# Tokens of v made by transposing the copied v, one block behind, in an attention layer of a four-layer network

## The chip, the cores and the metric

The kernel runs on one core of one Trainium2 chip. The metric is the device time of one launch in microseconds (us), the median of the runs shown. The engines of the core are TensorE (PE; its weight loads are PEld), VectorE (DVE), ScalarE (ACT), GpSimd (POOL) and SyncE (SP), which here only issues DMAs.

## What is computed

Four layers, each added to its own input after a group norm. The change lies in the first, windowed attention with top-4 routing on x of shape (8, 128, 56, 56). Cut to what matters:

```python
x = x + L0(_gn(x), W_qkv, b_qkv, lepe_w, lepe_b, W_o, b_o)

# L0, per image: 49 windows of 8 x 8 pixels, 8 heads of 16 channels
proj = xw @ W_qkv + b_qkv                  # q, k, v: 128 channels each
q_win, k_win = q.mean((2, 3)), k.mean((2, 3))
lepe = depthwise_conv3x3(v_img, lepe_w) + lepe_b
logit = einsum('npc,nqc->npq', q_win * SCALE, k_win)
_, r_idx = top_k(logit, 4)                 # four windows for each window
k_sel, v_sel = k[r_idx], v[r_idx]          # 256 keys and values
attn = softmax(einsum('bmqc,bmkc->bmqk', q_h * SCALE, k_sel))
o = einsum('bmqk,bmkc->bmqc', attn, v_sel)
out = (o + lepe) @ W_o + b_o
```

The weights of one softmax row add up to 1, so a bias that is added to every v comes out of the attention as that bias.

## The kernel before

One launch runs the four layers one after the other (`program` and what it calls). X, the whole activation, stays in SBUF with channels on the partitions. In the first layer a loop over the eight images (n) runs on every engine; the last image is written out once more behind the loop on VectorE and TensorE. An image has two stages. In the first, seven blocks b of 8 rows (448 pixels each, `BLK`) are projected; in the second, 49 windows attend. Order on an engine is the order of the code; between engines only semaphores order the work (`wait_ge` and `then_inc`).

The first stage, block by block. ScalarE normalises the block into xb (two slots, in the memory of PT) in the order window, row, column (L1561). TensorE multiplies it by the three parts of w_qkv into banks 0 to 2 or 4 to 6 by the parity of b: q (L1781), k (L1782), v (L1784; its moving operand is read back in the order of image rows). A fourth group of products (L1789) has the pixels on the output's partitions: the block's 448 pixels in four pieces as weights, w_v as moving operand, into bank 3 or 7. These are the tokens of v, what attention multiplies by later. ScalarE copies q (two copies, for even and odd heads, L1536) and the tokens (L1543, L1545) into vst, which has two slots. VectorE sums xb by windows (L1643), copies k with its bias (L1649) and v with its bias (L1652) into vpad, an image with a border of zeros. SyncE, in one queue, stores the rows of vpad to DRAM (L1419), then the tokens from vst (L1422, L1424); at b = 2 and 3, behind these, it issues three loads each that stack rows of the padded v for the depthwise convolution of blocks 0 and 1 (L1405). ScalarE may write a slot of vst again when its last store has landed (wait on s_vst ahead of L1543).

Then TensorE multiplies the window sums (L1796), waits for all seven copies into vst (s_V), does the depthwise products of block 0 (L1807, into bank 7) and the logits (L1825), and then the depthwise products of block 1. VectorE finds the four largest logits, SyncE brings the positions into one row (L1438), and GpSimd gathers the keys of the first window (L1501), with which the second stage begins. In that stage TensorE turns the probabilities with transposes (L1849).

The bias of v was left out of the tokens; the constant cb adds it, with the bias of the depthwise convolution, behind w_o (L1630, L1635).

Of the kernel before, what the change touches and what calls it, by code (L numbers as in the profile page):

```python
# [28 lines left out]
ALU = mybir.AluOpType  # L29
AXX = mybir.AxisListType.X  # L30

B, C, H, W = 8, 128, 56, 56
HW = H * W
ROWS = 8
BLK = ROWS * W
# [1110 lines left out]
def program(nc, a, out, last_stage=4):  # L1146
    root = ExitStack()
    with root:
# [37 lines left out]
        def passed(e):  # L1186

            e.sem_inc(s_passed, 1)
# [47 lines left out]
        with ExitStack() as c0:  # L1236
# [8 lines left out]
            s_padz = sem("pads_zero")  # L1245
            s_xb = sem("xb_ready")
            s_pq, s_pk, s_pv, s_pV = sem("q_product"), sem("k_product"), sem("v_product"), sem("vtok_product")
            s_q, s_k, s_v, s_V = sem("q_ready"), sem("k_ready"), sem("v_ready"), sem("vtok_ready")
            s_rep = [sem(f"v_rows_stacked{i}") for i in range(2)]
            s_ve, s_vi = sem("v_edges_stored"), [sem("v_rows_stored_even"), sem("v_rows_stored_odd")]  # L1250
            s_vst = [sem("v_stored_even"), sem("v_stored_odd")]
# [43 lines left out]
            Pr = sb("Pr", [C, 2, PAIRS, KEYS])  # L1295
            PT = sb("PT", [C, 2, PAIRS * 2 * C])

            xb = PT[:, 0, 0:2 * BLK].rearrange("p (s k) -> p s k", s=2)
            nmx = sb("nmx", [C, 2, PAIRS])
            den = sb("den", [C, 2, PAIRS])  # L1300
# [78 lines left out]
            with nc.Block() as block:  # L1379
# [95 lines left out]
                @block.gpsimd  # L1475
                def _(pool):
                    zero_border(pool, vpad[:].unsqueeze(1), s_padz)
                    for sm in (s_lp, s_xb, s_V, s_tk, s_kg, s_S, s_O, s_T, s_ev, s_nP, s_ex, s_o, s_Tc, s_mx):
                        pool.sem_inc(sm, 1)
                    pool.sem_inc(s_O, 2)  # L1480
                    pool.sem_inc(s_S, PAIRS - 1)
                    pool.sem_inc(s_pV, 2)
                    for k in range(2):
                        pool.sem_inc(s_vi[k], 16)
                    pool.sem_inc(s_vst[0], 16)
                    pool.sem_inc(s_vst[1], 16)
                    pool.sem_inc(s_row, 16)
                    pool.wait_ge(s_cst, 4)
                    with pool.Fori(0, B) as n:

                        pool.wait_ge(s_row, n * 16 + 32)
                        pool.wait_ge(s_q, n * NBLK + NBLK)
                        pool.wait_ge(s_k, n * NBLK + NBLK)
                        passed(pool)

                        def window(w, par):

                            pool.wait_ge(s_S, (n * P2 + w) * PAIRS)
                            passed(pool)
                            for r, i in enumerate(routes(pool, w)):  # L1500
                                ins = pool.tensor_copy(kg[:, par, r * W2:(r + 1) * W2], kT[:, bass.ds(i * W2, W2)])  # L1501
                            ins.then_inc(s_kg, 1)

                        def norm_first(w, par):

                            for i, pairs in enumerate((slice(0, 2), slice(2, 3))):
                                pool.wait_ge(s_rd, (n * P2 + w) * 2 + i + 1)
                                passed(pool)
                                k = pairs.stop - pairs.start  # L1510
                                pool.tensor_tensor(Pr[:, par, pairs, :], Pr[:, par, pairs, :],  # L1511
                                                   rden[:, par, pairs].unsqueeze(2).to_broadcast([C, k, KEYS]), ALU.mult)\
                                    .then_inc(s_nF, 1)

                        window(0, 0)
                        window(1, 1)
                        with pool.Fori(0, (P2 - 3) // 2) as k:
                            window(k * 2 + 2, 0)
                            norm_first(k * 2, 0)
                            window(k * 2 + 3, 1)  # L1520
                            norm_first(k * 2 + 1, 1)
                        window(P2 - 1, 0)
                        norm_first(P2 - 3, 0)
                        norm_first(P2 - 2, 1)
                        norm_first(P2 - 1, 0)
                    pool.wait_ge(s_S, (B * P2 + 1) * PAIRS)

                @block.scalar
                def _(act):
                    def evac_act(act, n, b):  # L1530
                        par = b % 2
                        act.wait_ge(s_pq, n * NBLK + b + 1)

                        act.wait_ge(s_S, n * P2 * PAIRS + PAIRS)
                        for i in range(2):
                            ins = act.activation(qT[:, b * NWIN:(b + 1) * NWIN, i * W2:(i + 1) * W2],  # L1536
                                                 bank[4 * par][:, 0:BLK].rearrange("p (w k) -> p w k", k=W2), ACT.Identity,
                                                 bias=bq[:, i:i + 1], scale=eoq[:, i:i + 1])
                        ins.then_inc(s_q, 1)
                        act.wait_ge(s_pV, n * NBLK + b + 3)  # L1540

                        act.wait_ge(s_vst[par], n * (STORED * (4 - par)) + STORED * (b // 2) + 16)
                        act.activation(vst[:, par, 0:3, :], bank[4 * par + 3][:, 0:384].rearrange("p (i c) -> p i c", c=C),  # L1543
                                       ACT.Copy)
                        act.activation(vst[0:64, par, 3, :], bank[4 * par + 3][0:64, 384:512], ACT.Copy).then_inc(s_V, 1)  # L1545
# [4 lines left out]
                    with act.Fori(0, B) as n:  # L1550
# [1 line left out]
                        act.wait_ge(s_id, n * IN_DVE + IN_DVE)  # L1552

                        act.wait_ge(s_O, n * P2 + 3)
                        for b in range(NBLK):

                            act.wait_ge(s_pV, n * NBLK + b + 1)
                            if b >= 2:
                                act.wait_ge(s_qs, n * NBLK + b - 1)
                            xw = xblk(n, b).rearrange("p (r w c) -> p w r c", r=ROWS, c=WIN)  # L1560
                            act.activation(xb[:, b % 2, :].rearrange("p (w r c) -> p w r c", r=ROWS, c=WIN), xw,  # L1561
                                           ACT.Identity, bias=Bb[:, bass.ds(n, 1)], scale=A[:, bass.ds(n, 1)])\
                                .then_inc(s_xb, 1)
                            if b >= 1:
                                evac_act(act, n, b - 1)
                        evac_act(act, n, NBLK - 1)

                        def exps(w, par):

# [47 lines left out]
                def _(dve):  # L1617
# [9 lines left out]
                                      lw[:].unsqueeze(2).to_broadcast([STACK, 3 * STRIPS, STRIP]), ALU.mult).then_inc(s_cst, 1)  # L1627
                    dve.wait_ge(s_cst, 1)
                    dve.tensor_scalar(bq[:], eoq[:], vec[:, 5:6], None, ALU.mult).then_inc(s_bq, 1)
                    dve.tensor_tensor(cb[:, 0:1], vec[:, 2:3], vec[:, 3:4], ALU.add).then_inc(s_cst, 1)  # L1630
                    input_mean(dve, 0)
                    input_var(dve, 0)
                    input_scale(dve, 0)
# [5 lines left out]
                    def image(n, more):  # L1639
                        for b in range(NBLK):  # L1640
# [6 lines left out]
                            if b == 0:  # L1647
# [1 line left out]
                            dve.tensor_scalar(kT[:, b * BLK:(b + 1) * BLK], bank[4 * par + 1][:, 0:BLK], vec[:, 1:2],  # L1649
                                              None, ALU.add).then_inc(s_k, 1)  # L1650
                            dve.wait_ge(s_pv, n * NBLK + b + 1)
                            dve.tensor_scalar(vpad[:, 1 + b * ROWS:1 + (b + 1) * ROWS, 1:1 + W],  # L1652
                                              bank[4 * par + 2][:, 0:BLK].rearrange("p (r c) -> p r c", c=W),
                                              vec[:, 2:3], None, ALU.add).then_inc(s_v, 1)
                        for i, sums in enumerate((qs, ks)):
                            dve.wait_ge(s_wp, n * 2 + 2)
                            dve.tensor_scalar(sums[:], bank[0][:, i * P2:(i + 1) * P2], b64[:, i:i + 1], None, ALU.add)\
# [96 lines left out]
                def _(pe):  # L1754
# [6 lines left out]
                    pe.wait_ge(s_padz, BORDERS)  # L1761

                    def image(n, more):
                        for b in range(NBLK):

                            if b == 0:
# [4 lines left out]
                                pe.wait_ge(s_ev, n * NBLK + 1)  # L1771
                            par = b % 2
                            xs = xb[:, par, :]
                            bq, bk, bv, bV = bank[4 * par:4 * par + 4]
                            pe.wait_ge(s_xb, n * NBLK + b + 2)
                            if b >= 2:
                                pe.wait_ge(s_q, n * NBLK + b - 1)
                                pe.wait_ge(s_k, n * NBLK + b - 1)
                                pe.wait_ge(s_v, n * NBLK + b - 1)
                                pe.wait_ge(s_V, n * NBLK + b)  # L1780
                            pe.matmul(bq[:, 0:BLK], w_qkv[:, 0:C], xs, start=True, stop=True).then_inc(s_pq, 1)  # L1781
                            pe.matmul(bk[:, 0:BLK], w_qkv[:, C:2 * C], xs, start=True, stop=True).then_inc(s_pk, 1)  # L1782

                            pe.matmul(bv[:, 0:BLK], w_qkv[:, 2 * C:3 * C],  # L1784
                                      xs.rearrange("p (w r c) -> p r w c", r=ROWS, c=WIN), start=True, stop=True)\
                                .then_inc(s_pv, 1)
                            for i in range(4):
                                m = 128 if i < 3 else 64
                                ins = pe.matmul(bV[0:m, i * C:(i + 1) * C], xs[:, i * 128:i * 128 + m],  # L1789
                                                w_qkv[:, 2 * C:3 * C], start=True, stop=True)  # L1790
                            ins.then_inc(s_pV, 1)

                        pe.wait_ge(s_qs, (n + 1) * NBLK)
                        pe.wait_ge(s_q, n * NBLK + NBLK)
# [1 line left out]
                            pe.matmul(bank[0][:, i * P2:(i + 1) * P2], w_qkv[:, i * C:(i + 1) * C], xsum[:],  # L1796
                                      start=True, stop=True).then_inc(s_wp, 1)
                        pe.wait_ge(s_V, n * NBLK + NBLK + 1)
                        pe.wait_ge(s_v, n * NBLK + NBLK)

                        def lepe(b, dx, to):

# [180 lines left out]
```

## Time and profile before

| what | us |
|---|---|
| median of 3 runs | 3834.01 |
| lowest and highest run | 3832.49, 3836.28 |
| the profiled execution | 3842.81 |
| its span | 3841.1 |
| TensorE busy in the span | 3509.6 |
| VectorE busy | 2425.3 |
| ScalarE busy | 2142.1 |
| GpSimd busy | 1751.5 |

The page and the views come from the one profiled execution; its times count from the start of the span. Busy times are summed over the whole span, so they don't say which engine holds up a stage.
### The profile page before, as it was taken

What the parts mean: (1) busy time and instruction counts of PE and PEld (TensorE: products, weight loads), DVE (VectorE), ACT (ScalarE), POOL (GpSimd) and SP (SyncE); (2) the same over time, 40 slices, a digit from 0 to 9 for tenths busy, and PEclk for the clock granted to TensorE, in tenths of its full rate; (3) what the DMA queues carried; (4) which work ended last, traced back from release to release, by engine and by line L of the source; (5) the groups of instructions that cost most, each with busy time, mean ns of one, the idle gap of its engine ahead of it and who ended that gap; (6) DMA issues with size and microseconds to landing.
All of it is one profiled execution on the core that took longest, in us unless ns stands there. A gap on an engine that the chain in (4) does not pass through costs nothing. (4 is left out here: it accounts for less than half of the span.)

```text
span 3841.1 us, 106844 instructions
## 1 busy us (share of the span) xinstructions
PE 3509.6 (91%) x30518; PEld 2926.3 (76%) x30518; DVE 2425.3 (63%) x6251; ACT 2142.1 (56%) x5921; POOL 1751.5 (46%) x2967
## 2 busy tenths in 40 slices
PE   6989888888989898969999999999999969979999
PEld 3555555555545555549999999999999969979998
DVE  4868687786868686873333333333333349988998
ACT  4868788787868787864443333333333324435554
POOL 2737465574737373750002333333334436646665
PEclk9999999999999999989999999999999989989999
DMA  6222321313232322211110000000001110000000
GB/s 213 66 90 76 91 75 60 100 47 113 56 103 63 96 71 89 79 65 44 49 49 23 0 0 0 0 0 0 0 0 61 60 31 1 1 14 34 34 34 34
DMA packets 202873, 194.34 MB, mean 51 GB/s; under 512 B 35744, under 2 KB 191136, under 8 KB 199456
## 3 DMA queue, kind: packets, MB, share of 16 engines
q1 hardware_dynamic: 171168, 177.15, 14.7%
q10 hardware_dynamic: 31360, 12.87, 1.2%
q8 instruction: 183, 3.00, 0.3%
q14 instruction: 162, 1.33, 0.1%
HBM read 123.30 MB, written 66.58 MB: 49 GB/s over the span
## 5 line engine op out<-in xcount | busy, mean ns | idle before, releaser
L196 PE MATMUL bank<-h,w_hh 128*128 128x128 f32 x8032 | 933.8, 275 | 0.0
L196 PEld LDWEIGHTS bank<-h,w_hh 128*128 128x128 f32 x8032 | 917.0, 192 | 0.0
L1574 ACT ACTIVATE Pr<-bank,nmx 128x256 f32<-128x256 f32 x1568 | 722.3, 473 | 189.1 <-DVE nmx L1673 185.1
L241 ACT ACTIVATE h<-bank,bg 128x128 f32<-128x128 f32 x1008 | 370.2, 367 | 818.3 <-PE bank L196 818.2
L1511 POOL TENSOR_TENSOR Pr<-Pr,rden 128x512 f32<-128x512 f32 (+1 forms) x784 | 661.3, 855 | 180.1 <-DVE rden L1733 133.7
L1673 DVE TENSOR_REDUCE nmx<-bank 128x1 f32<-128x256 f32 x1568 | 553.7, 414 | 98.5 <-PE bank L1836 94.6
L1501 POOL COPY kg<-kT 128x64 f32 x1568 | 305.5, 238 | 547.5 <-DMA row<-ix 309.2
L287 DVE SCALAR_TENSOR_TENSOR inp<-bank,b_in,tz 128x256 f32<-128x256 f32 x196 | 85.8, 479 | 697.7 <-ACT tz L224 697.7
L1836 PE MATMUL bank<-kg,qT 32*128 32x256 f32 x3136 | 411.9, 440 | 31.1 <-POOL kg L1501 22.3
L1583 ACT ACTIVATE PT<-bank 128x512 f32<-128x512 f32 x784 | 428.7, 610 | 18.5 <-PE bank L1849 18.5
L1849 PE MATMUL bank<-ident,Pr 128*128 128x128 f32 x3136 | 438.3, 284 | 0.0
L260 POOL CAST h_hi<-h 128x512 fp32r<-128x512 f32 x196 | 119.9, 612 | 685.2 <-ACT h L241 685.2
L1849 PEld LDWEIGHTS bank<-ident,Pr 128*128 128x128 f32 x3136 | 344.0, 143 | 82.1 <-issue 72.7
L1836 PEld LDWEIGHTS bank<-kg,qT 32*128 32x128 f32 x3136 | 216.6, 188 | 226.2 <-ACT Pr L1574 156.0
L1861 PE MATMUL bank<-PT,vg 128*32 128x128 f32 x6272 | 263.8, 279 | 133.2 <-ACT PT L1583 128.8
L1861 PEld LDWEIGHTS bank<-PT,vg 128*32 128x32 f32 x6272 | 164.0, 109 | 280.7 <-issue 173.7
L960 POOL TENSOR_TENSOR v_ring<-points,v_ring 128x896 fp32r<-128x896 f32 x128 | 270.4, 2135 | 177.2 <-ACT v_ring L991 177.2
L1574 ACT ACTIVATION_READ_ACCUMULATOR Pr<-bank,nmx 128x1 f32 x1568 | 317.8, 203 | 0.0
L661 PE MATMUL bank<-v_ring,u_hi 128*128 128x392 f32 x768 | 266.8, 347 | 27.7 <-POOL v_ring L960 27.7
L263 POOL TENSOR_TENSOR h_lo<-h,h_hi 128x512 fp32r<-128x512 f32 x196 | 251.8, 1285 | 35.2 <-POOL h_hi L260 35.2
L662 PE MATMUL bank<-v_ring,u_hi 128*128 128x392 f32 x768 | 262.7, 342 | 0.0
L663 PE MATMUL bank<-v_ring,u_lo 128*128 128x392 f32 x768 | 261.9, 341 | 0.0
(261 smaller groups left out, 6421.1 us busy)
## 6 DMA issues: line engine op xcount, KB each, us to landing
v_rows<-v_padded SPq DMA_DIRECT2D x168, 232.0 KB, 3.3
vg<-v_windows SPq DMA_DIRECT2D x1176, 32.0 KB, 2.1
first_gates<-gate_sums SPq DMA_DIRECT2D x28, 512.0 KB, 2.6
gate_sums<-first_gates SPq DMA_DIRECT2D x28, 512.0 KB, 3.5
v_padded<-vpad SPq DMA_DIRECT2D x56, 232.0 KB, 2.4
X<-in_x SPq DMA_DIRECT2D x8, 1568.0 KB, 15.0
vg<-v_windows ACTq DMA_DIRECT2D x392, 32.0 KB, 2.2
x_backup<-X SPq DMA_DIRECT2D x8, 1568.0 KB, 6.0
```

The source lines that it names most:

```text
L196: ins = pe.matmul(bank[m][:, tt * COLS:(tt + 1) * COLS], w_hh[:, k, m * 128:(m + 1) * 128], prev[:, k, :], start=False, stop=(k == NH - 1) ...
L241: act.activation(h[:, 2 * q + tt, m, :], bank[m][:, tt * COLS:(tt + 1) * COLS], ACT.Tanh, bias=bg[:, 0, m:m + 1]).then_inc(s_h, 1)
L661: pe.matmul(ps, w[0], x[0], start=first, stop=False)
L960: pool.tensor_tensor(halves(v[:, q % 3, 1], h), halves(pts, h), halves(v[:, q % 3, 0], h).bitcast(F32), ALU.subtract).then_inc(s_lo, 1)
L1501: ins = pool.tensor_copy(kg[:, par, r * W2:(r + 1) * W2], kT[:, bass.ds(i * W2, W2)])
L1511: pool.tensor_tensor(Pr[:, par, pairs, :], Pr[:, par, pairs, :], rden[:, par, pairs].unsqueeze(2).to_broadcast([C, k, KEYS]), ALU.mult)\
L1574: act.activation(Pr[:, par, j, :], bank[j][:, 0:KEYS], ACT.Exp, bias=nmx[:, par, j:j + 1], accum_out=den[:, par, j:j + 1])\
L1583: act.activation(PT[:, par, i * 512:(i + 1) * 512], bank[4 + i][:], ACT.Copy)\
L1673: dve.tensor_reduce(nmx[:, par, j:j + 1], bank[j][:, 0:KEYS], AXX, ALU.max, negate=True)\
L1836: pe.matmul(bank[j][:, 0:KEYS], qT[32 * j:32 * j + 32, w, :], kg[32 * j:32 * j + 32, par, :], start=True, stop=True).then_inc(s_S, 1)
L1849: ins = pe.transpose(bank[4 + j // 2][:, (j % 2 * 2 + c) * C:(j % 2 * 2 + c + 1) * C], Pr[:, par, j, c * C:(c + 1) * C], ident[:])
L1861: ins = pe.matmul(bank[6][32 * j:32 * j + 32, 0:C], vg[:, slot, c, 32 * j:32 * j + 32], PT[:, par, (2 * j + c) * C:(2 * j + c + 1) * C], s ...
```

## The change

The second set of products for the tokens goes. VectorE now copies v with its bias, in the order of windows, into a new tile vw (two slots, in the memory of Pr), and TensorE transposes it in four pieces into the same banks. This function, `tokens(b)`, runs one block behind: after the three products of block b come the transposes of block b - 1, and those of block 6 behind the loop. GpSimd copies vw into vpad, which puts the rows in image order; SyncE's store of the rows waits for that copy (s_v), and a new semaphore s_vw tells that vw is ready. On ScalarE the copy of the tokens becomes a function of its own, one block behind the copy of q, and normalising runs two blocks ahead. The tokens hold the bias of v now, and cb no longer does.

```diff
+            s_vw = sem("v_ready")
+            vw = Pr[:, 0].rearrange("p j k -> p (j k)")[:, 0:2 * BLK].rearrange("p (s k) -> p s k", s=2)
@@ GpSimd, at the head of each image
+                        for b in range(NBLK):
+                            pool.wait_ge(s_vw, n * NBLK + b + 1)
+                            passed(pool)
+                            pool.tensor_copy(vpad[:, 1 + b * ROWS:1 + (b + 1) * ROWS, 1:1 + W]
+                                             .rearrange("p r (w c) -> p w r c", c=WIN),
+                                             vw[:, b % 2, :].rearrange("p (w r c) -> p w r c", r=ROWS, c=WIN)).then_inc(s_v, 1)
@@ ScalarE
-                        for b in range(NBLK):
-
-                            act.wait_ge(s_pV, n * NBLK + b + 1)
+                        def normed(b):
                             if b >= 2:
+                                act.wait_ge(s_pv, n * NBLK + b - 1)
                                 act.wait_ge(s_qs, n * NBLK + b - 1)
...
+                        normed(0)
+                        normed(1)
+                        for b in range(NBLK):
+                            evac_act(act, n, b)
                             if b >= 1:
-                                evac_act(act, n, b - 1)
-                        evac_act(act, n, NBLK - 1)
+                                evac_tokens(act, n, b - 1)
+                            if b + 2 < NBLK:
+                                normed(b + 2)
+                        evac_tokens(act, n, NBLK - 1)
@@ VectorE
-                    dve.tensor_tensor(cb[:, 0:1], vec[:, 2:3], vec[:, 3:4], ALU.add).then_inc(s_cst, 1)
+                    dve.tensor_copy(cb[:, 0:1], vec[:, 3:4]).then_inc(s_cst, 1)
...
-                            dve.tensor_scalar(vpad[:, 1 + b * ROWS:1 + (b + 1) * ROWS, 1:1 + W],
-                                              bank[4 * par + 2][:, 0:BLK].rearrange("p (r c) -> p r c", c=W),
-                                              vec[:, 2:3], None, ALU.add).then_inc(s_v, 1)
+                            if b >= 2:
+                                dve.wait_ge(s_pV, n * NBLK + b + 1)
+                                dve.wait_ge(s_v, n * NBLK + b - 1)
+                            dve.tensor_scalar(vw[:, par, :], bank[4 * par + 2][:, 0:BLK], vec[:, 2:3], None, ALU.add)\
+                                .then_inc(s_vw, 1)
@@ TensorE
+                        def tokens(b):
+
+                            pe.wait_ge(s_vw, n * NBLK + b + 1)
+                            if b >= 2:
+                                pe.wait_ge(s_V, n * NBLK + b)
+                            for i in range(4):
+                                m = 128 if i < 3 else 64
+                                ins = pe.transpose(bank[4 * (b % 2) + 3][0:m, i * C:(i + 1) * C],
+                                                   vw[:, b % 2, i * 128:i * 128 + m], ident[:])
+                            ins.then_inc(s_pV, 1)
...
-                                pe.wait_ge(s_v, n * NBLK + b - 1)
-                                pe.wait_ge(s_V, n * NBLK + b)
+                                pe.wait_ge(s_vw, n * NBLK + b - 1)
...
-                            pe.matmul(bv[:, 0:BLK], w_qkv[:, 2 * C:3 * C],
-                                      xs.rearrange("p (w r c) -> p r w c", r=ROWS, c=WIN), start=True, stop=True)\
-                                .then_inc(s_pv, 1)
-                            for i in range(4):
-                                m = 128 if i < 3 else 64
-                                ins = pe.matmul(bV[0:m, i * C:(i + 1) * C], xs[:, i * 128:i * 128 + m],
-                                                w_qkv[:, 2 * C:3 * C], start=True, stop=True)
-                            ins.then_inc(s_pV, 1)
+                            pe.matmul(bv[:, 0:BLK], w_qkv[:, 2 * C:3 * C], xs, start=True, stop=True).then_inc(s_pv, 1)
+                            if b >= 1:
+                                tokens(b - 1)
+                        tokens(NBLK - 1)
...
                         pe.wait_ge(s_V, n * NBLK + NBLK + 1)
-                        pe.wait_ge(s_v, n * NBLK + NBLK)
+                        pe.wait_ge(s_vw, n * NBLK + NBLK)
```

## Rows read from the trace of the kernel before

**Rows 1.** The page: the span.

```profile
span 3841.1 us, 106844 instructions
```

**Rows 2.** Timeline of TensorE: starts of blocks, second image, then fifth image.

```profile
239.17 1.86 PE L1781 MATMUL bank<-PT,w_qkv 128*128 128x448 f32 x2 [2.88 <-ACT PT L1561]
...
245.59 1.02 PE L1781 MATMUL bank<-PT,w_qkv 128*128 128x448 f32 x2
...
869.21 1.86 PE L1781 MATMUL bank<-PT,w_qkv 128*128 128x448 f32 x2 [2.88 <-ACT PT L1561]
...
874.71 1.02 PE L1781 MATMUL bank<-PT,w_qkv 128*128 128x448 f32 x2
...
881.67 1.02 PE L1781 MATMUL bank<-PT,w_qkv 128*128 128x448 f32 x2
...
884.03 1.19 PE L1789 MATMUL bank<-w_qkv,PT 128*128 128x128 f32 x8
885.15 1.02 PE L1781 MATMUL bank<-PT,w_qkv 128*128 128x448 f32 x2
...
895.60 0.65 PE L1796 MATMUL bank<-window_sum,w_qkv 128*128 128x49 f32 x4
...
897.51 2.46 PE L1807 MATMUL bank<-v_rows,w_tap 96*32 96x448 f32 x24 [1.27 <-ACT vst L1545]
```

**Rows 3.** Timeline of ScalarE, fifth image: tokens of block 2, of block 6.

```profile
882.24 0.26 ACT L1545 ACTIVATE vst<-bank 64x128 f32<-64x128 f32 x1
...
896.72 0.49 ACT L1543 ACTIVATE vst<-bank 128x384 f32<-128x384 f32 x1 [2.21 <-DMA v_windows<-vst]
```

**Rows 4.** Waits over the span: us in total, times, longest us.

```profile
ACT vst L1543 <- DMA v_windows<-vst: 22.0, 7, 9.8
...
PE bank L1807 <- ACT vst L1545: 7.1, 8, 1.5
```

**Rows 5.** A stretch: busy time by engine, granted clock, DMA share, GB/s.

```profile
886.00:895.00 9.00, 9.00 (x38) 5.43 (x37) 4.79 (x8) 6.37 (x12) 0.00 (x0) 1.00 1.04 276
```

**Rows 6.** Timeline of SyncE, fifth image: stores and stacking loads.

```profile
882.75 0.39 SPq L1422 DMA_DIRECT2D v_windows<-vst  x1
...
884.04 1.39 SPq L1405 DMA_DIRECT2D v_rows<-v_padded  x3
...
890.92 0.50 SPq L1424 DMA_DIRECT2D v_windows<-vst  x1
```

**Rows 7.** Timeline of GpSimd, fifth image: the first gather of keys.

```profile
904.53 0.76 POOL L1501 COPY kg<-kT 128x64 f32 x4 [43.63 <-DMA row<-ix]
```

**Rows 8.** Timeline of TensorE in the attention stage: eight transposes.

```profile
940.98 1.09 PE L1849 MATMUL bank<-ident,Pr 128*128 128x128 f32 x8
941.91 0.54 PE L1818 MATMUL bank<-oT,w_o 128*128 128x448 f32 x1
```

**Rows 9.** Timeline of VectorE at the start of the fifth image.

```profile
874.71 0.62 DVE L1643 TENSOR_REDUCE window_sum<-PT 128x7 f32<-128x448 f32 x1 [5.64 <-issue]
...
875.83 0.68 DVE L1652 TENSOR_SCALAR vpad<-bank,vec 128x448 f32<-128x448 f32 x1
```

**Rows 10.** Groups by line and form: GpSimd; busy us, mean ns of one.

```profile
L960 POOL TENSOR_TENSOR v_ring<-points,v_ring 128x896 fp32r<-128x896 f32 x128 | 270.4, 2135 | 177.2 <-ACT v_ring L991 177.2
...
L260 POOL CAST h_hi<-h 128x512 fp32r<-128x512 f32 x196 | 119.9, 612 | 685.2 <-ACT h L241 685.2
```

**Rows 11.** Timeline of TensorE, sixth image: first depthwise products.

```profile
1108.51 4.16 PE L1807 MATMUL bank<-v_rows,w_tap 96*32 96x448 f32 x24 [1.46 <-ACT vst L1545]
```

**Rows 12.** Four more stretches, columns as in rows 5.

```profile
869.20:873.20 4.00, 3.99 (x6) 1.94 (x7) 0.00 (x0) 1.95 (x3) 0.00 (x0) 0.50 0.81 328
...
907.50:917.60 10.10, 9.59 (x60) 6.39 (x62) 6.28 (x21) 7.01 (x25) 6.65 (x15) 0.50 0.23 61
1119.10:1125.90 6.80, 5.85 (x29) 4.18 (x33) 4.55 (x16) 4.95 (x18) 4.84 (x12) 0.50 0.19 47
940.90:941.90 1.00, 1.00 (x15) 0.92 (x9) 0.90 (x5) 1.00 (x5) 0.76 (x4) 1.00 0.15 41
```

More of the change, by code:

```diff
@@ L1247, in program @@
             s_pq, s_pk, s_pv, s_pV = sem("q_product"), sem("k_product"), sem("v_product"), sem("vtok_product")
-            s_q, s_k, s_v, s_V = sem("q_ready"), sem("k_ready"), sem("v_ready"), sem("vtok_ready")
+            s_q, s_k, s_v, s_V = sem("q_ready"), sem("k_ready"), sem("v_padded_ready"), sem("vtok_ready")
+            s_vw = sem("v_ready")
             s_rep = [sem(f"v_rows_stacked{i}") for i in range(2)]
@@ L1539, in evac_act, with evac_tokens @@
                         ins.then_inc(s_q, 1)
+                    def evac_tokens(act, n, b):
+                        par = b % 2
                         act.wait_ge(s_pV, n * NBLK + b + 3)
@@ L1773, in image @@
                             xs = xb[:, par, :]
-                            bq, bk, bv, bV = bank[4 * par:4 * par + 4]
+                            bq, bk, bv = bank[4 * par:4 * par + 3]
                             pe.wait_ge(s_xb, n * NBLK + b + 2)
```

## The prediction

> **What bounds the kernel now.** I read the page first [rows 1]. The change touches only the stage that projects an image into q, k and v, which comes once in each of the eight images, so the averages over the whole span say little. I went on to TensorE's timeline of that stage in the fifth image (first product at 869.21), then to the other engines' and SyncE's timelines of the same stretch, and last to the waits.
>
> TensorE paces the seven blocks. From block 3 to block 4 is 885.15 - 881.67 = 3.48 us, and the eight token products (four products, each in two passes) are the 885.15 - 884.03 = 1.12 us at its end [rows 2]. But what follows the blocks waits for something else. After the window sums (895.60) TensorE idles 1.27 us before the first depthwise product at L1807, until ScalarE has copied the tokens of block 6 into vst [rows 2]. ScalarE itself stood idle 2.21 us for a DMA: vst has two slots, and the slot of block 6 is free only when the store of block 4 has landed [rows 3]. Over the run that wait has 7 cases, 22.0 us, and TensorE waits for vst at L1807 eight times, once an image [rows 4]. The landing is late because the DMA engines are full: busy share 1.04 from 886 to 895 [rows 5]. What fills them are the stacking loads of depthwise rows, three for block 0 from 884.04 and three for block 1. SyncE issues these, in its one queue, only behind the token store of block 2 (882.75), which waits for the vst copy that ends at 882.24 + 0.26 = 882.50; the last store of block 4 follows at 890.92 [rows 3, 6]. So the stage ends by this chain: tokens of block 2, store, stacking loads, store of block 4, vst of block 6, depthwise product, logits, routes, first gather on GpSimd at 904.53, released by the DMA of the routes [rows 7]. Nothing in it gets shorter when TensorE's blocks do; it gets later when the tokens of block 2 do.
>
> **The change part by part.** *Token products become transposes.* Four pieces instead of eight. Eight transposes of the same shape take 941.91 - 940.98 = 0.93 us from their start to the next product's [rows 8], so four take 0.47. A block becomes 3.48 - 1.12 + 0.47 = 2.83 us: 0.65 saved a block. ScalarE's own work per block (normalise, two q copies, two vst copies) is unchanged, and it idles about 1 us per block before vst now; cover is enough.
>
> *One block behind.* In block b TensorE now does q, k, v of b (2.36 us) and then the tokens of b-1. Fifth image: block 0 takes 874.71 - 869.21 = 5.50 [rows 2], without tokens 4.38, so block 1 starts at 873.59 and its three products end at 875.95. The tokens of block 0 need the copy vw(0), made by VectorE; it starts the image late (5.64 us of issue, then xsum, k), and its third step starts at 875.83 and takes 0.68 [rows 9], so vw(0) is ready at 876.51. Tokens of block 0 run 876.57 to 877.04, and block 2 starts there, 1.15 earlier than now (874.71 + 3.48 = 878.19). The tokens of block 2 end two shortened blocks later, at 877.04 + 2 x 2.83 = 882.70; today they end at 881.67. So they come 1.03 us later. In the second image block 0 is slower (245.59 - 239.17 = 6.42 [rows 2]), the spared tokens are worth more there: block 1 would start at 243.55, half its speed until about 245.3, its products end near 246.8, block 2 starts at 247.3 instead of 249.07, and the tokens of block 2 come 0.38 later. Between 0.38 and 1.03 I take 0.5 for seven images, because more images begin like the second than like the fifth, and two of them are today hardly held by the DMA. The first image is held by its input loads, 0 there. Sum: 7 x 0.5 = 3.5 us, passed on unchanged through SyncE's queue, as its distance from the first stacking load to the last store of block 4 (6.88 us [rows 6]) and the full DMA engines stay.
>
> *GpSimd writes the padded v.* Not in the trace. Bounds for a 128x448 copy: the 128x512 cast takes 0.61 us, the 128x896 two-input operation 2.14 [rows 10]; I take 0.6, since one input is nearest to the cast. SyncE's store of the rows of block 2 would come behind the token store of block 1, some 2 us after vw(2) is ready, so up to about 2 us it hides; at the upper bound it still does. GpSimd has been idle 43.63 us before its first gather [rows 7], nothing is queued behind. Beyond 2.2 us every rows store would slip by the excess.
>
> *VectorE* writes a plain tile in place of the bordered one, same size, 0.68. Its new waits (copy of b-2 taken, tokens of b-2 done) are for events a block old; behind it only the next window sums queue. *Bias in the tokens* changes one small constant: nothing.
>
> *TensorE's idle time before the depthwise product.* This is the larger term. With the shorter blocks, block 6 starts at 877.04 + 4 x 2.83 = 888.36, its tokens wait for vw(6) and end at 892.1, and the window sums are done by 892.8. The depthwise product starts at 897.51 + 1.03 = 898.54: 5.7 us idle instead of 1.27. What the trace shows of such gaps: after 1.27 us the product took 2.46 us, after 1.46 us in the sixth image it took 4.16 [rows 2, 11], as it would if most of it ran at the lower of the two clock levels, 1.2 in place of 2.4 GHz. After the 2.88 us before the fifth image's first product [rows 2] TensorE worked at granted 0.50, the lower level, for at least 4.0 us [rows 12]. So I expect the low level at L1807 in every image. Price: 4.16 - 2.46 = 1.70 at least, 2.46 if all 24 passes run at half speed; I take 2.2, since after that restart the 0.50 lasted 4.0 us of the 4.9 that the passes then take [rows 12]. Logits and routes follow directly, so it is all on the path. The first and the sixth image pay about 1.7 today, 0.5 more for these: 6 x 2.2 + 2 x 0.5 = 14.2 us.
>
> A rule speaks against transposes as such. Eight of them at 940.98 ran in a stretch at granted clock 1.00, at 0.93 / 8 = 0.116 us each [rows 8, 12]. The Trainium skill (TensorE: Matmul & The Clock Gate, Part 4: PE-mode transpose) says the full clock does not engage for transposes. By the row four cost 0.47 us, by the rule twice that, 0.94, and a block would still be shorter than today; the row decides. What it would mean for the clock of the products beside them is a rival below.
>
> **Sum.** 3.5 + 14.2 = 17.7 us. The profiled execution took 3842.8 us (span 3841.1), 8.8 above the median of 3834.0 of the three timed runs; the same stage is in both, so I add to each: profile 3860, median **3852**. Bounds: low end, lag 0, clock 6 x 1.7, less what comes back where attention begins. There the low clock held 10.1 us in the fifth image and 6.8 in the sixth, whose depthwise product had been slow [rows 12]; at half speed that is up to 1.65 us an image, say for five images 8: 3834 + 10 - 8 = 3836. High end: lag 7 x 1.03 = 7.2, clock 6 x 2.46 + 2 x 0.8 = 16.4: 3858, and a few more if the first image's tail slips.
>
> **The rivals.**
> - *Faster: the store keeps ahead of the blocks.* If the stacking loads no longer saturate the DMA (the fifth image's 1.04) and the store of block 4 lands as early as TensorE's window sums move, the image ends with TensorE: 892.1 + vst 0.65 instead of 897.51, less what is bounded by landing; even half of the 4 us gives 2 us x 8 = 16: 3818. Against it: at 2.83 us a block SyncE still reaches that store only behind six loads. It decides from the point where the store of block 4 lands before 892. Chance 0.11.
> - *The lag alone.* The clock holds over the gap, or the low stretch at attention's start shortens by as much. Then 3834 + 3.5 = 3838, no measurable change. For it: 1.27 us passed without a fall; against: it did not hold over 1.46 us, nor over 2.88 [rows 2, 11, 12]. Chance 0.14.
> - *The blocks do not get shorter* (ScalarE, or VectorE's late copy, paces them at 3.48) while the tokens still come a block late: tokens of block 2 at 1.15 + 2.36 - 0.5, some 2 us later than now, x 8 = 16, with the clock on top 3862 to 3870. ScalarE's busy time per block, 6.37 in 9.00 us [rows 5] or 2.5 per block of 3.48, leaves only 0.3 us. Chance 0.09.
> - *The clock falls inside the blocks.* Six blocks at half speed, 5.66 instead of 2.83 us, are 13 us over today's an image, 100 in all: 3930. The rule of the Trainium skill named above would do this. Against: the stretch with transposes at 1.00 [rows 12]. Chance 0.03.
>
> **How the numbers follow.** Forecast 0.63 at 3852, rivals 0.11, 0.14, 0.09 and 0.03. The range 3835 to 3866 takes in the forecast with its bounds, most of the lag alone and half of the third rival, about 0.8. About 0.2%, 7.7 us, is what a measurement of this kernel can tell from no change: slower is the forecast without its lowest part, the third and the fourth rival, 0.73; same the lag alone and that lowest part, 0.16; faster 0.11.
>
> **What the changed profile would show.** TensorE's blocks start 2.83 us apart, transposes in 0.47 us; vst of block 2 ends 0.4 to 1.0 us later from the image's first product, and with it the first stacking load; ScalarE's wait for the DMA before the last vst grows from 2.2 to some 5 us; TensorE idles 5 to 6 us before L1807's counterpart, whose 24 passes take 4.2 to 4.9 us at granted 0.50. I am wrong if that product still starts with TensorE's window sums, if it takes 2.5 us after the gap, or if GpSimd's copy takes over 2.2 us and SyncE waits for it.

## The result, and the profile after

| what | before | after |
|---|---|---|
| median of the timed runs, us | 3832.92 (3828.75 to 3836.28) | 3849.36 (3847.26 to 3851.79) |
| the profiled execution, us | 3842.81 | 3851.79 |
| ratio to before | | 1.0044, interval 1.0031 to 1.0057 |

The change makes the kernel 0.44% slower, some 16 us, although TensorE's blocks became shorter. The page of after gives its span first; that of before is [rows 1].

```profile
span 3850.0 us, 106644 instructions
```

TensorE's timeline of the fifth image, as in [rows 2]. The first product is at 873.87, so 4.66 us are to be taken off to compare with before (869.21).

```profile
873.87 1.86 PE L1810 MATMUL bank<-PT,w_qkv 128*128 128x448 f32 x2 [2.80 <-ACT PT L1571]
...
878.16 0.92 PE L1810 MATMUL bank<-PT,w_qkv 128*128 128x448 f32 x2
...
881.34 0.66 PE L1790 MATMUL bank<-ident,Pr 128*128 128x128 f32 x4 [0.76 <-DVE Pr L1672]
881.83 0.92 PE L1810 MATMUL bank<-PT,w_qkv 128*128 128x448 f32 x2
...
884.09 0.60 PE L1790 MATMUL bank<-ident,Pr 128*128 128x128 f32 x4
884.53 0.92 PE L1810 MATMUL bank<-PT,w_qkv 128*128 128x448 f32 x2
...
895.81 0.66 PE L1790 MATMUL bank<-ident,Pr 128*128 128x128 f32 x4 [0.34 <-DVE Pr L1672]
896.30 0.54 PE L1821 MATMUL bank<-window_sum,w_qkv 128*128 128x49 f32 x4
901.70 4.71 PE L1832 MATMUL bank<-v_rows,w_tap 96*32 96x448 f32 x24 [4.86 <-ACT vst L1556]
906.34 0.40 PE L1850 MATMUL bank<-ks,qs 128*49 128x49 f32 x2
```

The blocks are 884.53 - 881.83 = 2.70 us apart, before 3.48; four transposes take 884.53 - 884.09 = 0.44 us to the next product. The window sums stand 22.43 us after the first product, before 26.39. Then comes the bracket that matters: 4.86 us idle, ended by ScalarE's copy into vst. After it the same 24 passes take 4.71 us, before 2.46.

ScalarE's timeline shows the same stretch from the other side, as in [rows 3]: tokens of block 2, of block 5 and of block 6.

```profile
887.89 0.26 ACT L1556 ACTIVATE vst<-bank 64x128 f32<-64x128 f32 x1
...
897.02 0.49 ACT L1554 ACTIVATE vst<-bank 128x384 f32<-128x384 f32 x1 [2.12 <-DMA v_windows<-vst]
...
900.91 0.49 ACT L1554 ACTIVATE vst<-bank 128x384 f32<-128x384 f32 x1 [3.25 <-DMA v_windows<-vst]
```

The waits over the span, as in [rows 4]. ScalarE's wait for the stores has gone from 7 times and 22.0 us to 17 times and 52.9 us, TensorE's wait for vst from 7.1 to 40.2 us.

```profile
ACT vst L1554 <- DMA v_windows<-vst: 52.9, 17, 8.6
...
PE bank L1832 <- ACT vst L1556: 40.2, 8, 5.6
```

SyncE's queue, as in [rows 6]: the first stacking loads 15.81 us after the first product (before 14.83), the last store of block 4 at 22.96 (before 21.71), and far behind it the row of positions.

```profile
889.68 1.38 SPq L1407 DMA_DIRECT2D v_rows<-v_padded  x3
...
896.83 0.50 SPq L1426 DMA_DIRECT2D v_windows<-vst  x1
...
908.23 0.90 SPq L1440 DMA_DIRECT2D row<-ix  x1
```

Four stretches, columns as in [rows 5, 12] (the granted clock is the column behind the five engines): blocks, the depthwise products, the logits and what follows, the start of attention.

```profile
889.70:895.00 5.30, 5.30 (x22) 2.97 (x21) 3.77 (x6) 4.82 (x10) 1.22 (x2) 1.00 0.89 226
...
901.70:906.20 4.50, 4.50 (x24) 1.01 (x24) 0.00 (x0) 0.00 (x0) 0.00 (x0) 0.50 0.22 61
906.40:910.60 4.20, 4.20 (x28) 1.18 (x26) 0.68 (x4) 0.54 (x1) 0.00 (x0) 0.50 0.01 0
910.90:922.00 11.10, 9.38 (x57) 6.12 (x54) 6.54 (x21) 7.24 (x27) 7.37 (x25) 0.50 0.20 54
```

The blocks, transposes among them, run at 1.00; from the gap on, all is at 0.50. GpSimd and VectorE, as in [rows 7, 9]: the padded copy of block 6, the first gather, and VectorE's first block.

```profile
895.92 0.61 POOL L1496 COPY vpad<-Pr 128x448 f32<-128x448 f32 x1 [2.08 <-DVE Pr L1672]
910.98 0.77 POOL L1509 COPY kg<-kT 128x64 f32 x4 [14.45 <-DMA row<-ix]
```

```profile
879.48 0.62 DVE L1660 TENSOR_REDUCE window_sum<-PT 128x7 f32<-128x448 f32 x1 [5.69 <-issue]
...
880.61 0.68 DVE L1672 TENSOR_SCALAR Pr<-bank,vec 128x448 f32<-128x448 f32 x1
```

The same rows in all eight images of the two profiled executions, summed:

| part of an image, sum of eight, us | before | after | difference |
|---|---|---|---|
| first product to first depthwise product | 236.96 | 231.43 | -5.5 |
| first depthwise product to logits | 22.53 | 37.11 | +14.6 |
| logits to first gather | 37.13 | 37.21 | +0.1 |
| first gather to the next image (seven) | 1218.20 | 1220.15 | +2.0 |
| start of the first image; tail of the last | 19.20; 202.98 | 18.60; 201.22 | -0.6; -1.8 |

That makes +8.7, which is the difference between the two traces at the first recurrent product (1737.0 and 1745.7); behind it they agree to 0.3 us. The profiled execution of before took 9.9 us more than its median, that of after 2.4, so 7.5 us of the timed 16.4 are not in this pair of traces. Which part the timed runs of before do faster can't be seen.

### The profile page after: what moved, and what is told of

The parts are those of the page before. It is cut to its first block and busy times, and to the rows that moved or that the text cites. A ratio compares the mean times of both kernels' runs of the same rounds, so it can differ in the third digit from the quotient of the medians.

```text
span 3850.0 us, 106644 instructions
## 1 busy us (share of the span) xinstructions
PE 3493.2 (91%) x30294; PEld 2896.1 (75%) x30294; DVE 2427.2 (63%) x6251; ACT 2140.6 (56%) x5921; POOL 1777.6 (46%) x3023
```

## The experiments

My theory: the image's first stage ends by the chain of stores, so shorter blocks only lengthen TensorE's wait, and the wait puts TensorE on its lower clock level. The rival: the stage is late by the lag of a block that the change adds (tokens, copy and stores one block behind), and the clock has little part in it. Ratios are to the kernel before, which was run anew beside each group of runs: its median is 3838.91 us beside e1 to e4, 3831.49 beside the repeat and e6 to e8, and 3835.88 beside e9 and e10. So a difference between ratios of two groups is less sure than one within a group.

**The changed kernel once more**, beside e6, e7 and e8. No edit.

> The changed kernel itself, beside the other three on one chip, so that they can be compared with it directly. First measured at 1.0044 of the kernel before. Expected 1.003 to 1.006, with the depthwise product at 4.64 us in every image.

1.0042 (1.0029 to 1.0056). From the first depthwise product to the logits it is 4.64 us in six images, and 4.16 and 4.60 in the first and last. It repeats.

**Work in the gap (e1).** Six products that nobody reads, between the window sums and the wait for vst.

```diff
+                        for i in range(6):
+                            pe.matmul(bank[4][:, 0:3 * C], w_qkv[:, 0:C], w_qkv[:], start=True, stop=True)
                         pe.wait_ge(s_V, n * NBLK + NBLK + 1)
```

> The changed kernel with six products of 384 columns put into TensorE's idle stretch between the window sums and the first depthwise product; their output is never read. Theory (low clock at the depthwise product): the granted clock stays at 1.00 over the gap, the 24 passes take 2.5 us and not 4.7, so about 2.2 us an image come back, 8 x 2.2 = 18 us: 3831 against 3849 for the change, a ratio to the kernel before of about 1.000. Rival (the lag of the tokens costs the time, whatever the clock): the fill is hidden in the gap and changes nothing, 3849, ratio 1.004.

0.9983 (0.9974 to 0.9991). TensorE's timeline of the fifth image (first product at 861.86), and two stretches with columns as above:

```profile
884.25 0.54 PE L1821 MATMUL bank<-window_sum,w_qkv 128*128 128x49 f32 x4
884.63 4.10 PE L1824 MATMUL bank<-w_qkv 128*128 128x384 f32 x12
889.57 1.33 PE L1834 MATMUL bank<-v_rows,w_tap 96*32 96x448 f32 x12 [0.84 <-ACT vst L1556]
```

```profile
889.60:892.20 2.60, 2.60 (x28) 0.85 (x29) 0.00 (x0) 0.04 (x1) 0.00 (x0) 1.00 0.35 101
897.40:904.00 6.60, 5.50 (x24) 3.88 (x24) 3.74 (x12) 3.85 (x16) 4.25 (x15) 0.50 0.15 41
```

The depthwise product starts no earlier, 889.57 - 861.86 = 27.71 us after the first product against 27.83 in after. But it runs at 1.00, and from it to the logits it is 2.39 us in all eight images, against 4.64. Useless work alone takes the kernel from 1.0044 to 0.9983, some 23 us by the ratios and 18.8 by the medians of the two (3849.36 and 3830.57, run apart), by either more than the whole 16 us that the change lost. In the two traces the stretch from the depthwise product to the logits gives 18.0 us of it (37.11 and 19.14 in all images). The gap costs the clock, and the clock costs the time. The rival could not have given this: the lag is still in this kernel.

**Without the wait, in after (e2) and in before (e3).** The depthwise products read stacked rows, not vst; the wait for all seven copies keeps order for the attention behind them. Six are waited for there, the seventh ahead of the first scores.

```diff
-                        pe.wait_ge(s_V, n * NBLK + NBLK + 1)
+                        pe.wait_ge(s_V, n * NBLK + NBLK)
...
+                        pe.wait_ge(s_V, n * NBLK + NBLK + 1)
                         scores(0, 0)
```

> The changed kernel; the first depthwise product waits for the tokens of blocks 0 to 5 only (its bank 7 was used by block 5 last), and the wait for those of block 6 stands ahead of the first scores. Theory (the chain over the store of block 4 and vst of block 6 holds the depthwise product): it starts at 24 us after the image's first product instead of 28, at the high clock, logits 6 us earlier; the routes then wait in SyncE's queue behind the token store of block 6 and come about 5 us earlier: 8 x 5 = 40 us, 3809, ratio 0.994. Rival (the depthwise product waits for its stacked rows or for DMA in general): start unchanged near 28, 3849.

0.9949 (0.9936 to 0.9962).

> The kernel before with the same earlier depthwise product. Theory: TensorE's own blocks end at 27 to 28 us there, so only the 0.2 to 1.3 us of waiting go, and the two slow products: 8 x 0.8 = 6 us, 3827, ratio 0.998. If the shorter blocks of the change are worth something once the wait is gone, this one stays some 15 to 20 us slower than the changed kernel with the same edit. Rival (the change costs time by itself, in transposes or GpSimd's copy): it is the faster of the two.

0.9974 (0.9963 to 0.9985). The medians of e2 and e3 are 3819.45 and 3830.05: the changed kernel is ahead, as the theory had it, but by 10.6 us and not by 15 to 20. In after the depthwise product moved from 27.8 to 23.8 us after the first product (mean of images two to eight), in before from 28.4 to 27.7. In e2 its 24 passes take 2.46 us again, so the logits come 6.3 us earlier than in after. SyncE's queue of e2 in the third image (first product at 442.99) shows why only 4.6 of these arrive at the first gather:

```profile
470.74 0.40 SPq L1424 DMA_DIRECT2D v_windows<-vst  x1
471.34 0.50 SPq L1426 DMA_DIRECT2D v_windows<-vst  x1
472.34 0.91 SPq L1440 DMA_DIRECT2D row<-ix  x1
```

The logits start at 469.01, but the row of positions stands in the queue behind the token store of block 6, which still waits for vst. So from the logits to the first gather it is 6.31 us, in after 4.65 (means of eight images). The chain of stores has only found its next place.

**Stacking loads later (e4).** The loads for block 1 go behind the token store of block 4, not ahead of it.

```diff
-                            if 2 <= b <= 3:
+                            if b in (2, 4):
...
-                                    stack(n, b - 2, dy)
+                                    stack(n, b // 2 - 1, dy)
```

> The changed kernel with the stacking loads of block 1 issued behind the token store of block 4 instead of behind that of block 3; nothing else. Theory (six stacking loads ahead of that store are what makes vst of block 6 late): with three of them gone from ahead of it the store lands some 4 us earlier, the first depthwise product starts at about 24 us after the image's first product, after a gap of about 1 us and at the high clock; logits 6 us earlier, 8 x 6 = 48 us, 3801, ratio 0.992. Rival (landing is set by DMA latency or by the tokens themselves): depthwise product within 1 us of 28, 3842 to 3849.

0.9962 (0.9949 to 0.9975): the direction was right, the size was not. ScalarE's copies of blocks 5 and 6 and the depthwise product, fifth image (first product at 861.23):

```profile
883.93 0.49 ACT L1554 ACTIVATE vst<-bank 128x384 f32<-128x384 f32 x1 [1.70 <-DMA v_windows<-vst]
...
885.45 0.49 ACT L1554 ACTIVATE vst<-bank 128x384 f32<-128x384 f32 x1 [0.87 <-DMA v_windows<-vst]
```

```profile
886.24 4.16 PE L1832 MATMUL bank<-v_rows,w_tap 96*32 96x448 f32 x24 [2.06 <-ACT vst L1556]
```

Two things I had left out: the store of block 3, beside the loads of block 0, holds the copy of block 5, so the product starts at 25.0 us and not at 24; and 2.06 us of idle time are still enough to be followed by the low clock in this row, 4.16 us in place of 2.46. That the stacking loads in front of the store of block 4 delay it is shown: with three of them moved it lands at 24.2 us instead of 27.0.

**Both edits (e6), and both in the kernel before (e9).** The diffs of e2 and e4 together.

> Both edits at once: the depthwise products wait only for the tokens of block 5, and the stacking loads of block 1 go behind the token store of block 4. If the stage ends by the chain of stores alone, the gains add up in part: the routes leave right behind the last token store, which comes some 2.5 us earlier than with the first edit alone, so the first gather on GpSimd starts near 30.0 us after the image's first product instead of 32.0 to 32.9, and the time is 0.990 to 0.993 of the kernel before (the first edit alone 0.9949). Rival: the routes then wait for the logits and VectorE's choice, not for the stores, and the two edits are worth no more than the first alone, 0.995.

0.9926 (0.9912 to 0.9939), the fastest kernel of this study: 0.74% under before, 1.2% under after.

> The kernel before with the two edits that free the stage from the stores: depthwise products that wait only for the tokens of block 5, stacking loads of block 1 behind the token store of block 4. If the blocks of the kernel before end at 27.2 us after the first product whatever the stores do, the depthwise product cannot start before 27.5, the first gather comes at 34.4 to 34.7 as with the first edit alone, and the time is 0.996 to 0.998 of the kernel before. The same two edits gave the changed kernel 0.9926; the difference, some 0.45%, is then what the change itself saves on TensorE when no store hides it. Rival: the stores in the kernel before are as much to blame as TensorE, and the second edit brings it to 0.994 or less; then the change itself is worth little.

0.9982 (0.9972 to 0.9992). TensorE of e6, then SyncE of e6, then TensorE of e9, all in the fifth image (first products at 853.30 and 860.51):

```profile
877.01 2.46 PE L1832 MATMUL bank<-v_rows,w_tap 96*32 96x448 f32 x24 [0.95 <-ACT vst L1556]
...
885.61 0.83 PE L1861 MATMUL bank<-kg,qT 32*128 32x256 f32 x8 [2.78 <-POOL kg L1509]
```

```profile
880.00 1.53 SPq L1426 DMA_DIRECT2D v_windows<-vst  x1
882.02 0.91 SPq L1440 DMA_DIRECT2D row<-ix  x1
```

```profile
887.69 0.65 PE L1796 MATMUL bank<-window_sum,w_qkv 128*128 128x49 f32 x4
888.27 2.46 PE L1807 MATMUL bank<-v_rows,w_tap 96*32 96x448 f32 x24
...
896.10 0.71 PE L1836 MATMUL bank<-kg,qT 32*128 32x256 f32 x8 [2.76 <-POOL kg L1501]
```

In e9 TensorE's own blocks are the limit: the depthwise product follows the window sums with no gap, at 27.76 us, and freeing the stores brings nothing beyond e3. In e6 it starts at 23.71. So with the stores out of the way the change itself is worth 0.9982 - 0.9926 = 0.56%, some 21 us or 2.7 us an image. The two were not run side by side: by their medians it is 25.8 us (3829.17 and 3803.40), and e10, which is e6 with a little more work and was run beside e9, is 18.6 us under e9. It follows through the image as a gain of 4.1 us at the depthwise product (23.6 against 27.7, means of images two to eight), 3.4 at the first gather (31.3 against 34.7; I had expected 30.0 in e6, but the row still waits a little for the last token store) and 2.4 at the next image (205.8 against 208.2, images two to seven).

**GpSimd's copy doubled (e7).** A second copy of v into a spare tile ahead of the padded one.

```diff
+            spare = sb("spare", [C, 2, BLK])
...
+                            pool.tensor_copy(spare[:, b % 2, :], vw[:, b % 2, :])
```

> The changed kernel with one more copy of v on GpSimd, into a spare tile, ahead of each padded copy, 0.6 us per block. If GpSimd's work is hidden (my step), the time is that of the changed kernel, 1.003 to 1.006. Rival: the rows of v are late through GpSimd and the stores with them; then each block's stores slip by 0.6 us, the last store of block 4 and with it the depthwise product by 0.6 us an image, 5 us or 0.13% in all: 1.0055 to 1.007.

1.0050 (1.0036 to 1.0064), beside 1.0042 of the changed kernel: the intervals overlap in most of their width and can't tell my step from its rival. The trace can. SyncE's stores of the rows of blocks 0 and 2 in the fifth image (first product at 874.81):

```profile
883.74 0.34 SPq L1422 DMA_DIRECT2D v_padded<-vpad  x1
...
888.01 0.38 SPq L1422 DMA_DIRECT2D v_padded<-vpad  x1
```

Block 0's rows leave at 8.93 us, 0.45 later than in after (8.48), block 2's at 13.20 (13.22 in after), and the first stacking load and the landing of block 4 differ by at most 0.14 us in the means of images two to eight. From block 2 on the copy is hidden, even when it is 0.6 us longer.

**The transposes in their own block (e8).** One part of the change undone.

```diff
-                            if b >= 1:
-                                tokens(b - 1)
-                        tokens(NBLK - 1)
+                            tokens(b)
```

> The changed kernel with the transposes of a block in that same block, not one behind: TensorE then waits in each block for VectorE's copy of v. Blocks get longer: 2.36 us of products, the copy 0.68 us and its handing over, 0.47 us of transposes, near 3.7 us instead of 2.70. If the lag of one block costs what I predicted (0.5 us an image), the token store of block 2 comes earlier by as much, at the price of a TensorE that ends later and so idles less before the depthwise product: the clock holds in most images and the time is 0.998 to 1.001 of the kernel before. If the lag cost nothing and only the clock did, the same two ends apply with the store of block 2 no earlier than 13.9 us after the first product. Rival: the longer blocks themselves pace the stores, and the depthwise product starts later than 29 us: 1.004 or more.

1.0113 (1.0097 to 1.0128). The sign of the forecast was wrong. The rival's condition and price came true: on average (images two to eight) the depthwise product starts 32.8 us after the first product, in after 27.8. But longer blocks are only a part of its reason. TensorE and VectorE, fifth image (first product at 886.97), and the first and the second block's stretch:

```profile
894.42 1.12 PE L1790 MATMUL bank<-ident,Pr 128*128 128x128 f32 x4 [2.60 <-DVE Pr L1672]
895.33 1.70 PE L1810 MATMUL bank<-PT,w_qkv 128*128 128x448 f32 x2
...
900.74 0.66 PE L1790 MATMUL bank<-ident,Pr 128*128 128x128 f32 x4 [0.78 <-DVE Pr L1672]
901.23 0.92 PE L1810 MATMUL bank<-PT,w_qkv 128*128 128x448 f32 x2
```

```profile
893.69 0.68 DVE L1672 TENSOR_SCALAR Pr<-bank,vec 128x448 f32<-128x448 f32 x1
```

```profile
894.40:898.30 3.90, 3.88 (x8) 2.22 (x9) 0.49 (x1) 1.23 (x3) 0.61 (x1) 0.50 0.16 61
900.80:905.00 4.20, 3.42 (x15) 1.96 (x16) 2.31 (x4) 2.60 (x6) 1.07 (x2) 1.00 0.20 67
```

Blocks are 3.70 us apart, as expected, but VectorE starts each image late (its copy of block 0 begins 6.72 us after the first product), and now block 1 waits for it: it starts at 8.36, in after at 4.29. In this image the clock stays low over that wait, too, to 12.8 us. So the lag of one block, which I had counted as a cost, is what hides most of VectorE's late start.

**Work ahead of the first scores (e10).** e6 with four products that nobody reads in the 2.78 us of its last bracket.

```diff
+                        for i in range(4):
+                            pe.matmul(bank[4][:, 0:3 * C], w_qkv[:, 0:C], w_qkv[:], start=True, stop=True)
                         scores(0, 0)
```

> The changed kernel with both edits, and four filler products of 384 columns (2.6 us of work nobody reads) in TensorE's 2.8 us of waiting for the first gather. If the low clock at the start of attention is started by that gap as the one before the depthwise product was, the low stretch near 30 to 42 us after the first product shrinks or goes, and up to 1.2 us an image come back: 0.990 to 0.9925. Rival: attention's own light load holds the clock down whatever stands before it; then 0.9926 again, or up to 0.9935 where the fillers hold the scores up.

0.9941 (0.9927 to 0.9955): no gain that could be told from e6. One stretch of the start of attention in the fifth image (first product at 848.40):

```profile
879.90:890.80 10.90, 9.32 (x68) 5.61 (x66) 7.06 (x24) 7.50 (x28) 8.32 (x26) 1.00 0.21 57
```

The clock does hold there, 1.00 where e6 shows a low stretch of 6.8 us; three of images two to seven have no low clock in attention at all, the other three still have one stretch or two. It pays nothing measurable; that TensorE isn't what the other engines wait for there would explain it, but wasn't tried.

## Why the prediction was right, point by point

The forecast of 3852 us, its mechanism and its sign hold; one of the two terms of the sum does not, so that its nearness to the result is in part luck.

- **What bounds the stage** was read rightly. Wait lifted (e2), stores moved (e4) or both (e6): each makes the changed kernel faster, and none of it comes from TensorE's blocks. In before the margin was small: without the wait the depthwise product came 0.7 us earlier (e3). ScalarE's wait before the last vst grew to 3.25 us and not to some 5, because the copy of block 5 now waits too, 2.12 us.
- **The clock term** was 14.2 us. The traces show 14.6: 4.64 us in every image against 2.39 in six and 4.09 in two. The idle time that I had at 5.7 us is 4.68 to 5.62, and the 4.9 us that I gave the passes at most were 4.71. e1 shows that it is the gap: with work in it the passes take 2.46 us.
- **The lag term** was 3.5 us and is where the working failed, at two of its steps. The delay itself: in the fifth image the tokens of block 2 are copied 0.99 us later, within what I had there (1.03), but in images like the second it is none (14.17 against 14.22, where I had 0.38), and the mean of images two to eight is 0.2, not 0.5. Then "passed on unchanged": the store of block 4 was issued 0.3 us later on average (21.97 against 21.68), yet landed 0.5 us sooner (26.99 against 27.53), since from issue to landing it took 5.02 us in place of 5.85. So the term came out as -5.5 us in this pair of traces, and as -3.9 with the trace of the repeat. The repeat shows 5.02 again and e7 5.15, while e3, with the order of before, shows 5.27; part of the difference may be the one trace of before, and the rest stays open.
- **Why the sum still fits**: the timed difference is 16.4 us (16.8 in the repeat) against 17.7 forecast, while the pair of traces has 8.7. The clock's 14.6 is most of it. The lag's 3.5 shows in neither trace of after, and the 2.0 of attention does not repeat: the trace of the repeat has -1.2 there. That the timed runs of before lack the late stores of its trace would close the account, but no run shows it. The spread of the runs points that way: before ranges over 19.7 us (15 runs, 3829.05 to 3848.78), e9 beside it, in which TensorE no longer waits for vst, over 4.2 us (11 runs, 3828.26 to 3832.41).
- **What comes back at the start of attention**: I let the low stretch there shorten by up to 8 us in all. It did not shorten. It became one stretch from the gap to deep in attention, 24.4 to 48.3 us after the first product in the fifth image, and the way from the first gather to the next image got 0.3 us longer, in the repeat 0.2 us shorter: what the low clock costs there is not clear of the difference between two traces of one kernel.
- **Blocks**: 2.83 forecast, 2.70 measured; q, k and v take 2.26 there, not 2.36, and the transposes 0.44 (0.47). Block 2 starts at 7.96 (7.83).
- **GpSimd's copy**: 0.61 us, the lower of my bounds, and hidden even when doubled (e7). SyncE did wait for it, seven times up to 3.4 us, at block 0 alone, where VectorE is late and nothing else is due.
- **The page against the row**: the Trainium skill (TensorE: Matmul & The Clock Gate, Part 4: PE-mode transpose) has it that the full clock does not engage for transposes. e8 has both levels side by side: four take 895.33 - 894.42 = 0.91 us in a stretch at 0.50 and 901.23 - 900.74 = 0.49 in one at 1.00. The row decides: these transposes follow the granted clock, and blocks that contain them hold it. Whether transposes with no products beside them would raise it, no run shows.
- **The rivals.** *The store keeps ahead* failed in the change itself, and e6 shows what it takes: with the loads moved it lands at 24 us, and the gain is there. *The lag alone*: e1 is that case, and came at 0.9983, better than the 1.001 that I gave it: the lag was smaller, and the filler also spares the two slow products that the trace of before has. *The blocks do not get shorter* and *the clock falls inside the blocks* are excluded by the timeline.

## What to carry to other kernels

Before an engine's work is shortened, look up what ends its stage: if it is another chain, the engine only waits longer, and on TensorE the wait itself can cost more than the work saved, because the products behind it run at 1.2 GHz. Look then for the wait that needn't be there (an order kept one step too early, loads issued ahead of a store that someone waits for): with these moved the same change that lost 0.44% gave 0.56%. A step moved one block behind can be a cover rather than a delay; ask whose lateness it hides.

## What the runs showed of the hardware that was not expected

- The clock stayed at 0.50 for 23.9 us (24.4 to 48.3) although TensorE was busy in 4.50 of 4.50, 4.20 of 4.20 and 9.38 of 11.10 us of it; in e1, without the gap, the low stretch was 10.2 us or less.
- The length of the idle time did not tell by itself whether the depthwise product ran slow: 1.31 and 1.46 us in before, 1.08 in the first image of e6 and 2.06 in e4 were followed by slow passes; 1.27 in before, 1.59 in the fifth image of e8 and 1.66 in the seventh of e1 were not.
- The token store of a block (two DMAs) needs, from the issue of the first to the landing of the second, 2.4 to 2.5 us at blocks 0 and 2, and 4.7 to 6.6 us at block 4, behind six stacking loads (before and after, images two to seven); with three of these moved behind it, 3.2 to 4.1 us (e4 and e6).
